# Edges loaded first, node tables and head weights dealt out between the turns of a sort

## The chip, the cores and the metric

The kernel runs on one core of one Trainium2 chip. The metric is the device time of one execution, in microseconds (us), as the median over runs. The profile shows one execution, with rows for TensorE (PE, and PEld for its weight loads), VectorE (DVE), ScalarE (ACT), GpSimd (POOL) and SyncE (SP, which here only issues DMA transfers).

## The reference

Two layers of a graph network over 3125 nodes of 256 features and 53125 edges, in float32. Only the first layer's first half and the transfers of the rest are touched.

```python
xn = _layernorm(x, axis=-1)
x = x + _L0_gnn_ref(xn, W, a_self, a_neigh, bias, edge_weight, src, dst) + _L0_mix_ref(xn[None], ...)[0]
x = x + _L0_ffn_ref(_layernorm(x)[None], ...)[0]          # half the nodes, picked by a score
xn = _layernorm(x, axis=-1)
x = x + _L1_gnn_ref(xn, edge_index, ...) + _L1_mix_ref(xn[None], ...)[0]   # two graph convolutions
x = x + _L1_ffn_ref(_layernorm(x)[None], ...)[0]          # 16 experts, two for each node
# _L0_gnn_ref, per head h of 4:
feats = einsum('nf,hfo->hno', x, W); s_self = feats.a_self; s_neigh = feats.a_neigh
e = leaky_relu(s_self[edge_row] + s_neigh[edge_col]) * adj_val
alpha = softmax of e over the edges of one row
out = relu(sum over the edges of alpha * feats[edge_col] + bias)
# _L0_mix_ref, per head h of 8: random-feature attention with phi of queries and keys
phi(u) = exp(u @ proj.T - |u|^2 / 2) / 16 + eps;  kv = phi_k^T v;  attn = phi_q kv / (phi_q . sum phi_k)
```

## The kernel before

**Stages.** The program is a chain of blocks; at the end of a block all engines wait for one another. The nodes are 25 tiles of 125 lines. In order: `constants` makes identity matrices and zeros, loads x into `b.x` and the three graph weights with their attention vectors, extends each weight by its products with the vectors (`gw`, 24 DVE instructions) and stores it; `make_keys` loads the edges (`raw`: source and target as 127 lines of 416 and a last line of 293) and their weights, and makes sort keys of tile, place and parity; `sort_keys` sorts two lists of 128 x 512 keys; `decode_keys` turns them back into edges; `norm_tables` (which 0) makes the LayerNorm of x, the table of graph features `table[0]` in DRAM, the transposed nodes `xts` and the scores split into three bfloat16 parts; `mix0_keys` is the keys half of the attention; `listed_edges` lists the edges with their weights; then come the graph's aggregation with `mix0_queries`, a load of x again (`xin`), `edge_mean`, the feed-forward part, the tables of the second layer (`norm_tables` and `mean_tables`, same helper), two more graphs, the experts, and a last normalization that stores the output.

**The sort.** DVE does compare-and-exchange steps along the free dimension. Steps between partitions need a turn: for each of the two lists PE transposes four blocks of 128 x 128 into PSUM and ACT copies them back; 14 turns in all, numbered from 0, the the first after DVE's first phases. The order on PE and ACT is written out by hand; the list `ready` holds for each transposition how many DVE instructions it waits for.

**Head weights.** `HeadWeights` loads Wk, Wq, Wv (transposed) and Wo, 8.4 MB, in `make_keys` after the edges (`heads.load`, L1715), multiplies the key weights with the projection on PE in `make_keys` and the query and value weights in `sort_keys`, in units of one product and its copy by ACT. `heads.vector` (L1805 on) splits a key bias on DVE at the end of the sort, then `heads.store` stores 8.4 MB on SP.

**Records.** An edge's weight lies in a table `records` in DRAM, in 440 columns. POOL gathers it by indirect DMA, one instruction for each column (L639), into a ring of six sets of eight columns; DVE picks the wanted entries, a half set at a time, in two pieces, `hold` and `take` (L651 to L663). The first four sets are gathered in `norm_tables`, the others in `mix0_keys`. There DVE does one piece for each of the 200 items (head and tile) and the rest in a loop after the last item:

```python
if i < len(items):
    (records.take if i % 2 else records.hold)(v, i // 2)
...
for half in range(len(items) // 2, 2 * SETS):
    records.hold(v, half)
    records.take(v, half)
```

**Transfers.** All loads and stores above are issued by SP in the order of the text. Node arrays move as 125 lines, edges as 127, weights as 128.

## Time and profile before

| what | value |
|---|---|
| median of 3 runs | 5988.0 us (5987.91 to 6004.67) |
| profiled execution | 5989.58 us, span 5987.9 us, mean granted PE clock .82 |
| busy | PE 4147.9 us (69%), DVE 3123.5 (52%), POOL 2004.4 (33%), ACT 1264.4 (21%) |
| constants | 0 to 43.9 us |
| make_keys | 43.9 to 111.3 |
| sort_keys | 111.3 to 340.4 |
| decode_keys | 340.4 to 367.3 |
| norm_tables 0 | 367.3 to 438.9 |
| mix0_keys | 438.9 to 1136.3 |
| listed_edges, graph 0 and mix0_queries | 1136.3 to 2286.5 |
| load of xin | 2286.5 to 2320.8 |
| the rest | 2320.8 to 5987.9 |

Since each stage is a block, the table's lines add up to the span; the share of busy time over the whole span is a mean over stages with different limits.

### The profile page before, as it was taken

The numbers are of one execution on the slowest core, as the hardware profiler recorded it, in microseconds if no ns is written. First come the engines' busy times: TensorE is split into PE (matmuls) and PEld (weight loads), VectorE is DVE, ScalarE is ACT, GpSimd is POOL, SyncE is SP. The second block draws the span as 40 slices with busy tenths as digits, with TensorE's granted clock in tenths as the row PEclk, the third lists the DMA queues.
The fourth block names the chain that finished last, engine by engine and source line by source line (L and its number), as shares of the span: only waits on it lengthen the run. The fifth ranks groups of instructions, "written<-read, shape, count | busy, mean of one in ns | idle before, by whom it ended". The sixth has DMA issues, their size and how long they took to land. (4 is left out here: it accounts for less than half of the span.)

```text
span 5987.9 us, 60816 instructions
## 1 busy us (share of the span) xinstructions
PE 4147.9 (69%) x16735; PEld 2351.3 (39%) x16736; DVE 3123.5 (52%) x6600; ACT 1264.4 (21%) x3632; POOL 2004.4 (33%) x1961
## 2 busy tenths in 40 slices
PE   3139999698999992367898555558766666632882
PEld 2124555345555551255444322234333333321550
DVE  5843333356666664556688554454455544442225
ACT  1112333101222220121002333320122222220220
POOL 0035566300555550000003666621244444403004
PEclk9569999799999996678999777676678777756995
DMA  3023111342222230000440222234222122213112
GB/s 107 0 98 102 53 52 50 86 156 75 76 78 79 84 71 29 2 27 10 146 143 21 83 83 83 85 86 141 80 64 64 55 59 64 57 57 112 51 49 66
DMA packets 205304, 431.32 MB, mean 72 GB/s; under 512 B 50861, under 2 KB 122865, under 8 KB 204506
## 3 DMA queue, kind: packets, MB, share of 16 engines
q0 software_dynamic: 90240, 214.88, 13.6%
q1 hardware_dynamic: 114776, 213.00, 10.7%
q8 instruction: 132, 2.16, 0.2%
q14 instruction: 156, 1.28, 0.1%
HBM read 382.71 MB, written 44.90 MB: 71 GB/s over the span
## 5 line engine op out<-in xcount | busy, mean ns | idle before, releaser
L1558 PE MATMUL ps<-arena 128*125 128x260 f32 (+1 forms) x2640 | 884.2, 465 | 484.6 <-DVE arena L1521 255.2
L1497 POOL DMA_INDIRECT arena<-table,low x880 | 870.1, 989 | 809.2 <-ACT arena L1578 447.4
L1521 DVE TENSOR_TENSOR arena<-arena,ps 125x260 f32 (+1 forms) x1320 | 558.3, 423 | 682.6 <-remote 245.8
L1558 PEld LDWEIGHTS ps<-arena 128*125 128x125 f32 x2640 | 497.0, 215 | 860.0 <-issue 508.6
L1497 POOL DMA_INDIRECT arena<-table,pack x440 | 454.9, 1034 | 672.6 <-DVE arena L1535 512.5
L639 POOL DMA_INDIRECT records_got<-records,pack x440 | 433.2, 984 | 617.2 <-POOLq L493 322.3
L1576 ACT ACTIVATE arena<-arena,ex 128x64 f32<-128x64 f32 (+1 forms) x1320 | 408.0, 388 | 373.1 <-PE ps L1558 184.8
L1921 PE MATMUL ps<-w,xts 128*125 128x512 f32 x800 | 399.7, 622 | 0.0
L1297 PE MATMUL ps<-arena 100*128 100x512 f32 (+1 forms) x496 | 296.7, 682 | 26.5 <-DVE arena L1246 26.0
L801 PE MATMUL ps<-ident,rows 125*128 125x125 f32 x150 | 35.1, 420 | 329.8 <-DVE rows L775 200.3
L1970 DVE SCALAR_TENSOR_TENSOR shift<-sq,offset 125x1 f32<-125x1 f32 x200 | 31.9, 160 | 422.5 <-ACT junk L1946 329.0
L1277 PE MATMUL ps<-arena,nbr 125*100 125x512 bf16 (+1 forms) x990 | 223.0, 456 | 42.1 <-DVE arena L1246 24.9
L732 POOL TENSOR_TENSOR root<-mean,half 125x25 f32<-125x25 f32 x7 | 30.3, 4329 | 652.7 <-DVE mean L727 652.7
L2734 DVE TENSOR_TENSOR room<-ps,room 128x1000 f32<-128x1000 f32 (+3 forms) x130 | 149.8, 1152 | 187.9 <-remote 137.3
L1235 DVE TENSOR_SCALAR arena<-arena,line 125x512 bf16<-125x512 bf16 (+1 forms) x248 | 98.4, 397 | 281.9 <-DMA arena<-edge_rows 158.7
L2106 PE MATMUL ps<-kvo,phi 128*125 128x257 f32 x800 | 212.5, 388 | 23.1 <-DVE x L2149 21.7
L1530 DVE TENSOR_TENSOR arena<-row_no,lane 128x500 f32<-128x500 f32 x330 | 222.0, 673 | 0.1
L1535 DVE TENSOR_TENSOR arena<-arena,ex 128x1024 f32<-128x1024 f32 (+1 forms) x220 | 209.7, 953 | 0.0
L1929 PE MATMUL ps<-xn,phi 125*128 125x257 f32 x800 | 207.5, 382 | 0.0
L2084 PE MATMUL ps<-xts,w 128*128 128x500 f32 (+1 forms) x448 | 191.9, 551 | 9.8 <-DMA w<-wp_q 9.8
L1929 PEld LDWEIGHTS ps<-xn,phi 125*128 125x128 f32 x800 | 152.9, 191 | 108.3 <-issue 96.6
L1921 PEld LDWEIGHTS ps<-w,xts 128*125 128x125 f32 x800 | 134.4, 187 | 143.0 <-issue 143.0
(436 smaller groups left out, 6941.7 us busy)
## 6 DMA issues: line engine op xcount, KB each, us to landing
arena<-edge_rows SPq DMA_DIRECT2D x88, 640.0 KB
arena<-edge_rows SPq DMA_DIRECT2D x54, 512.0 KB
arena<-edge_rows SPq DMA_DIRECT2D x44, 500.0 KB
w<-in_moe_w SPq DMA_DIRECT2D x32, 512.0 KB
arena<-table,low POOLq DMA_INDIRECT x880
sorted_rows<-zeros SPq DMA_DIRECT2D x1, 8250.0 KB
xin<-sorted_rows SPq DMA_DIRECT2D x64, 128.0 KB, 2.0
made<-yo SPq DMA_DIRECT2D x64, 128.0 KB
```

The costliest lines, as they stand in the source:

```text
L639: pool.indirect_dma_start(self.got[:, s % self.RING, j].rearrange("p c f -> p (c f)"), None, self.b.records[:, :], bass.IndirectOffsetOnAx ...
L1277: last = e.matmul(ps[n * span:(n + 1) * span, self.picks[s % len(self.picks)], :], lhsT=self.nbr3[:, m, :], rhs=self.hot_n[:, s % 2, n * P ...
L1297: e.matmul(ps[:, self.sum_bank, :], lhsT=self.fold[:, 124 - 4 * at:252 - 4 * at], rhs=self.picked[:, q % 2, :], start=at == 0, stop=at == ...
L1497: p.indirect_dma_start(self.got[:, s % RING, j, :], None, self.table[:, :], bass.IndirectOffsetOnAxis(ap=self.g["nbr"][:, k:k + 1], axis=0 ...
L1521: v.tensor_tensor(acc_k, acc_k, ps[0:ROWS, self.bank(k), 0:width], ALU.add).then_inc(self.dve_acc, 1)
L1530: v.tensor_tensor(self.sel[:, i], b.row_no[:, 0:ROWS].unsqueeze(1).to_broadcast([128, 4, ROWS]), g["lane"][:, k0:k0 + 4].unsqueeze(2).to_b ...
L1535: v.tensor_tensor(self.msg[:, i, 0:some, 0:D].rearrange("p j (h f) -> p j h f", h=heads), self.got[:, s % RING, 4 * m:4 * m + some, :].rea ...
L1558: e.matmul(ps[0:ROWS, self.bank(4 * u + j), 0:width], lhsT=self.sel[:, u % 3, j, :], rhs=self.msg[:, u % 3, j, :], start=True, stop=True). ...
L1576: a.activation(self.msg[:, n % 3, j, h * wide:(h + 1) * wide], self.got[:, s % RING, 4 * m + j, h * wide:(h + 1) * wide], ACT.Copy, scale= ...
L1921: last = e.matmul(ps[0:ROWS, i % 2, :], lhsT=xts[:, k, rows], rhs=w[:, h % 2, k, :], start=False, stop=k == 1)
L1929: last = e.matmul(ps[:, 2 + m, 0:D + 1], lhsT=phi[:, (i - 2) % 3, 128 * m:128 * m + 128], rhs=xn[:, t, :], start=t == 0, stop=t == TILES - 1)
L2106: last = e.matmul(ps[0:ROWS, 3, 0:D + 1], lhsT=phi[:, r % 2, m, i * ROWS:(i + 1) * ROWS], rhs=kvo[:, 2 * h + m, :], start=m == 0, stop=m == 1)
```

## The change

The constants' work is no block of its own any more. Its DVE and POOL parts stand in `make_keys`: the small ones first, the weights' products (`const.weights`) at the end of DVE's stream. Its stores of zeros and weights go behind the head loads in the sort. SP now loads the edges first, x directly into `xn` second, the graph weights third; the head loads move into the sort. There is no load of x into `b.x`.

A class `FirstTables` takes the place of `norm_tables` 0. In `make_keys` ACT sums x and its squared deviations, 25 instructions each (`sums`, L263 to L272), and POOL makes the root. In the sort, ACT normalizes a tile, PE transposes it and multiplies it with `gw`, and ACT copies the results; `rows` has room for five tiles, so that tile u waits for the store of tile u − 5. The split of the scores into three parts (`split`) stands on DVE in `listed_edges`.

In the sort, PE and ACT do `units_ahead(turn)` units ahead of a turn: 27 of the tables and five of the heads ahead of turn 0, four ahead of an even one, none to two ahead of an odd one. `heads.vector` moves to the middle of the sort. The head weights lie in memory of `kvo`, `x` and `wvt`.

All 440 gathers stand in `mix0_keys`, and its pieces are spread over the 200 items. Transfers of 125 or 127 lines are split into 112 lines (`BULK`) and the rest: edges, edge weights, x, `xin`, the broadcast `every` of the feed-forward part, table stores of the second layer and the output. The 25 stores of `FirstTables`, the zeros and `sorted_rows` are not split.

```diff
+BULK = 112
+PARTS = (slice(0, BULK), slice(BULK, ROWS))
...
+    def store(self, sp):
+        for t in range(TILES):
+            sp.wait_ge(self.act_r, t + 1)
+            sp.dma_start(self.table[0:ROWS, t, :], self.rows[:, t % GROUP, :]).then_inc(self.stored[t % GROUP], 16)
...
+    def scalar(self, a):
+        xn, ps = self.xn, self.b.ps
+        a.wait_ge(self.pool_root, 2)
+        for t in range(TILES + 2):
+            if t < TILES:
+                a.activation(xn[:, t, 0:D], xn[:, t, 0:D], ACT.Identity, scale=self.root[:, t:t + 1], bias=self.shift[:, t:t + 1]).then_inc(self.act_n, 1)
+            u = t - 1
+            if 0 <= u < TILES:
+                a.wait_ge(self.pe_t, u + 1)
+                a.activation(self.xts[:, :, u * ROWS:(u + 1) * ROWS], ps[:, u % 2, 0:2 * ROWS].rearrange("p (k n) -> p k n", k=2),
+                             ACT.Copy).then_inc(self.act_x, 1)
+            u = t - 2
+            if 0 <= u < TILES:
+                a.wait_ge(self.pe_p, u + 1)
+                if u >= GROUP:
+                    a.wait_ge(self.stored[u % GROUP], 16 * (u // GROUP))
...
-                sp.dma_start(raw[0:127, i, :], src[0:127 * ECOLS].rearrange("(p c) -> p c", c=ECOLS)).then_inc(loaded, 16)
+                for some in (slice(0, BULK), slice(BULK, 127)):
+                    sp.dma_start(raw[some, i, :], src[0:127 * ECOLS].rearrange("(p c) -> p c", c=ECOLS)[some]).then_inc(loaded, 16)
...
-            heads.load(sp)
+            first.load(sp)
+            const.load(sp)
...
+def units_ahead(turn):
+
+    if turn == 0:
+        return TILES + 2 + 5
+    return 4 if turn % 2 == 0 else (turn + 1) // 6
...
@@ sort_keys, DVE, SP and PE
             for k in range(10, 17):
+                if k == 13:
+                    heads.vector(v)
                 turn()
...
-            heads.vector(v)
...
         def _(sp):
+            heads.load(sp)
+            const.store(sp)
+            first.store(sp)
             heads.store(sp)
+            sp.wait_ge(const.stored, 128)
+            first.landed(sp)
...
-            heads.tensor(e, ("q",), True)
+            work = chain(first.tensor(e), heads.tensor(e))
             for i, (pl, count, which) in enumerate(ready):
+                if i % 2 == 0:
+                    for _ in islice(work, units_ahead(i // 2)):
+                        pass
+                if i == 0:
+                    e.wait_ge(first.act_x, TILES)
+                    e.wait_ge(first.act_r, TILES)
                 e.wait_ge(dve_did, count)
...
@@ mix0_keys, DVE
+            def pieces_due(i):
+
+                return max(0, min(i - lead, len(items) - lead)) * (4 * SETS) // (len(items) - lead)
...
-                if i < len(items):
-                    (records.take if i % 2 else records.hold)(v, i // 2)
+                while piece < pieces_due(i):
+                    (records.take if piece % 2 else records.hold)(v, piece // 2)
+                    piece += 1
```

SP at the program's start, before: the graph weights and their vectors, x, zeros, and only then the edges (`raw`).

```order
8 L149 DMA vectors<-in_L_gnn_a_dst 128x256
9 L149 DMA vectors<-in_L_gnn_a_src 128x256
10 L150 DMA x<-in_x 125x25x256
11 L153 DMA table<-zeros 125x256
...
17 L158 DMA graph_weights<-gw 128x528 x2
...
21 L353 DMA raw<-in_src 127x416
22 L354 DMA raw<-in_src 1x293
23 L353 DMA raw<-in_dst 127x416
24 L354 DMA raw<-in_dst 1x293
25 L356 DMA weight<-in_edge_weight 127x416
26 L357 DMA weight<-in_edge_weight 1x293
```

The same place after the change:

```order
1 L503 DMA raw<-in_src 112x416
2 L503 DMA raw<-in_src 15x416
3 L504 DMA raw<-in_src 1x293
4 L503 DMA raw<-in_dst 112x416
5 L503 DMA raw<-in_dst 15x416
6 L504 DMA raw<-in_dst 1x293
7 L507 DMA weight<-in_edge_weight 112x416
8 L507 DMA weight<-in_edge_weight 15x416
9 L508 DMA weight<-in_edge_weight 1x293
10 L232 DMA xn<-in_x 112x25x256
11 L232 DMA xn<-in_x 13x25x256
21 L512 DMA records<-rec 128x832
```

The edges moved from the twelfth load and later to the first six; x stands behind them, and no stores stand between them and the end of `make_keys`.

PE in `make_keys` and the sort up to the first turn, before: key-head products (`wt` with `projt`), the count over `least`, the query heads, eight pairs of value heads (one pair shown), and the transpositions of the first turn (`keys`).

```order
2 L1747 MATMUL ps<-projt,wt 128x256 x32
3 L1754 MATMUL ps<-projt,column 8x256 x2
4 L345 MATMUL ps<-least,ones 128x52
...
7 L1747 MATMUL ps<-projt,wt 128x256 x32
8 L1758 MATMUL ps<-column,projt 128x8 x4
9 L1768 MATMUL ps<-wo,wvt 128x256 x4
10 L1773 MATMUL ps<-wo,column 1x256 x2
...
25 L476 MATMUL ps<-ident,keys_1_41 128x128 x4
26 L476 MATMUL ps<-ident,keys_1_43 128x128 x4
27 L476 MATMUL ps<-ident,keys_1_41 128x128 x4
28 L476 MATMUL ps<-ident,keys_1_43 128x128 x4
```

The same stretch after the change:

```order
2 L494 MATMUL ps<-least,ones 128x52
...
5 L304 MATMUL ps<-ident,xn 128x125 x4
6 L314 MATMUL ps<-gw,xts 125x264 x2
7 L304 MATMUL ps<-ident,xn 128x125 x2
8 L314 MATMUL ps<-gw,xts 125x264 x2
...
52 L314 MATMUL ps<-gw,xts 125x264 x4
53 L1929 MATMUL ps<-projt,wt 128x256 x20
54 L647 MATMUL ps<-ident,keys_1_36 128x128 x4
55 L647 MATMUL ps<-ident,keys_1_38 128x128 x4
56 L647 MATMUL ps<-ident,keys_1_36 128x128 x4
```

The key-head products moved from ahead of the count to behind 25 node tiles (L304 the transposition, L314 the product) in the sort; the transpositions of the first turn stand behind both.

SP in the sort, before: it holds the stores of the heads alone.

```order
39 L1821 DMA query_column<-in_bq_columns 128x16
40 L1823 DMA key_bias<-parts 8x3x512
41 L1825 DMA wp_k<-wt 128x4096
42 L1827 DMA wp_q<-wt 128x4096
43 L1829 DMA wvo<-wvt 128x4096
44 L1830 DMA bvo<-bvo 1x2048
```

After the change:

```order
26 L1903 DMA wt<-in_Wk_T 128x16x256
31 L1906 DMA wvt<-in_Wv_T 128x16x256
32 L1907 DMA x<-in_L_mix_Wo 128x16x256
33 L160 DMA table<-zeros 125x256
34 L161 DMA table<-zeros 26x3x256
...
40 L165 DMA graph_weights<-gw 128x516
41 L237 DMA table<-rows 125x256 x25
42 L2007 DMA query_column<-in_bq_columns 128x16
44 L2011 DMA wp_k<-wt 128x4096
```

The head loads (L1903 to L1907) and the stores of zeros now stand ahead of the 25 stores of table rows, which stand ahead of the stores of the heads.

## Rows read from the trace of the kernel before

**Rows 1.** Windows by stage (sort, node tables, keys half): each engine's busy us, PE clock, DMA share, GB/s.

```profile
111.30:340.40 229.10, 67.44 (x280) 49.72 (x280) 193.54 (x607) 29.45 (x53) 0.00 (x0) 0.59 0.07 28
367.30:438.90 71.60, 30.72 (x150) 24.12 (x150) 30.46 (x83) 16.59 (x50) 38.05 (x33) 0.74 0.25 78
438.90:1136.30 697.40, 663.22 (x1947) 339.73 (x1947) 231.96 (x567) 194.61 (x616) 399.45 (x408) 0.97 0.24 62
```

**Rows 2.** Windows: 128-line stores, a 125-line load, the feed-forward behind its broadcast; same columns.

```profile
324.00:339.00 15.00, 0.00 (x0) 0.00 (x0) 0.00 (x0) 0.00 (x0) 0.00 (x0) 0.50 1.00 421
2290.00:2318.00 28.00, 0.00 (x0) 0.00 (x0) 0.00 (x0) 0.00 (x0) 0.00 (x0) 0.50 0.33 110
2636.00:2786.00 150.00, 146.82 (x627) 117.50 (x625) 104.03 (x171) 32.05 (x62) 0.00 (x0) 1.00 0.00 0
```

**Rows 3.** Timeline of DVE, start and keys: start us, us, instruction, idle before, releaser.

```profile
11.00 0.42 DVE L177 TENSOR_TENSOR prod<-gw,vectors 128x256 f32<-128x256 f32 x1 [9.21 <-DMA vectors<-in_L_gnn_a_src]
...
20.11 0.42 DVE L179 TENSOR_REDUCE gw<-prod 128x1 f32<-128x256 f32 x1
...
64.70 0.59 DVE L304 TENSOR_SCALAR tile<-raw 128x832 int32<-128x832 int32 x1 [17.88 <-DMA raw<-in_dst]
...
104.81 0.21 DVE L322 COPY total<-ps 128x52 f32<-128x52 f32 x1 [10.51 <-PE ps L345]
...
111.36 0.39 DVE L406 SCALAR_TENSOR_TENSOR keys<-keys 128x128 f32<-128x128 f32 x1 [0.56 <-PEq L254]
```

**Rows 4.** Timeline of SP's queue at the program's start, last of its nine loads.

```profile
4.92 0.43 SPq L149 DMA_DIRECT2D vectors<-in_L_gnn_a_src  x1
```

**Rows 5.** Page, part 5: POOL's power, all seven together (mean 4329 ns).

```profile
L732 POOL TENSOR_TENSOR root<-mean,half 125x25 f32<-125x25 f32 x7 | 30.3, 4329 | 652.7 <-DVE mean L727 652.7
```

**Rows 6.** Timeline of ACT and DVE in the sort: a head unit, first turn, last work.

```profile
118.80 0.60 ACT L1788 ACTIVATE wt<-ps 128x512 f32<-128x512 f32 x1 [1.13 <-PE ps L1747]
...
177.07 0.39 DVE L406 SCALAR_TENSOR_TENSOR keys<-keys 128x128 f32<-128x128 f32 x1 [1.24 <-ACT keys L484]
...
320.50 0.41 DVE L1808 CAST parts<-rows 8x512 bf16<-8x512 f32 x1
...
340.43 0.06 DVE L528 MEMSET ext<- 110x4 f32 x1 [17.19 <-PEq L368]
```

**Rows 7.** Timeline of PE in the node tables: one tile's product early, two later.

```profile
399.75 2.09 PE L963 MATMUL ps<-gw,xts 128*125 128x264 f32 x4
...
416.27 1.05 PE L963 MATMUL ps<-gw,xts 128*125 128x264 f32 x4
...
417.38 1.05 PE L963 MATMUL ps<-gw,xts 128*125 128x264 f32 x4
```

**Rows 8.** Timeline of POOL, PE, DVE and ACT where the keys half starts.

```profile
452.34 1.98 PE L1921 MATMUL ps<-w,xts 128*125 128x512 f32 x4
...
458.28 0.95 POOL L639 DMA_INDIRECT records_got<-records,pack  x1 [0.30 <-issue]
...
471.85 7.44 POOL L639 DMA_INDIRECT records_got<-records,pack  x1 [0.31 <-issue]
...
460.53 0.43 DVE L1963 TENSOR_SCALAR column_sums<-ps 128x257 f32<-128x257 f32 x1 [21.56 <-remote]
...
461.96 0.38 ACT L1946 ACTIVATE junk<-ps 125x256 f32<-125x256 f32 x1 [30.42 <-remote]
```

**Rows 9.** Timeline of DVE at the keys half's end: last product instruction, last piece.

```profile
1114.25 0.87 DVE L1989 SCALAR_TENSOR_TENSOR kvo<-bvo,gram,ps 128x256 f32<-128x256 f32 x2 [3.53 <-PE ps L1903]
...
1132.23 0.69 DVE L663 TENSOR_REDUCE listed<-records_found 128x8 f32<-128x512 f32 x1
```

**Rows 10.** Timeline of DVE and SP at three seams.

```profile
2320.77 0.26 DVE L1638 TENSOR_SCALAR inv<-arena 125x100 f32<-125x100 f32 x1 [34.13 <-PEq L1675]
...
2866.26 0.50 DVE L2430 MEMSET room<- 125x528 f32 x1 [5.11 <-PEq L936]
...
5980.64 0.27 SPq L853 DMA_DIRECT2D out_x<-x  x1
```

More of the change, by code:

```diff
@@ L242, in sort_edges, with make_keys @@
         with ExitStack() as c2:
-            heads = HeadWeights(b, c2)
-            make_keys(b, buf, own, low, parity, heads)
-            at = sort_keys(b, buf, parity, heads)
+            heads = HeadWeights(b, c2, kvo)
+            const.streams(c2, heads.wvt)
+            first.streams(c2, const)
+            make_keys(b, buf, own, low, parity, const, first)
+            at = sort_keys(b, buf, parity, heads, const, first)
         decode_keys(b, plans, [buf[pl][at] for pl in range(2)])
-def make_keys(b, buf, own, low, parity, heads):
+def make_keys(b, buf, own, low, parity, const, first):
     nc, ps = b.nc, b.ps
@@ L335, in _ @@
                 step(v.tensor_scalar(in_pairs(buf[pl][0][:], 1)[1], in_pairs(buf[pl][0][:], 1)[1], -1.0, None, ALU.mult))
+            const.weights(v)
         @block.scalar
         def _(a):
[L339 removed]
+            first.sums(a)
         @block.tensor
         def _(e):
[L343 removed]
+            e.wait_ge(const.dve_did, 1)
             e.wait_ge(dve_did, at["counted"])
[L345 removed]
+            e.matmul(ps[:, 7, 0:2 * SLOTS], lhsT=b.ones[:], rhs=least[:].rearrange("p a t -> p (a t)"), start=True,
                      stop=True).then_inc(pe_did, 1)
@@ L477, in _ @@
                 last_one.then_inc(pe_did, 1)
+            for _ in work:
+                pass
         @block.scalar
         def _(a):
-            heads.scalar(a, ("q",), True)
+            work = chain(first.scalar(a), heads.scalar(a))
             for i, (pl, count, which) in enumerate(ready):
+                if i % 2 == 0:
+                    for _ in islice(work, units_ahead(i // 2)):
+                        pass
                 a.wait_ge(pe_did, i + 1)
                 a.activation(buf[pl][1 - which][:], ps[:, i % 4, :], ACT.Copy).then_inc(act_did, 1)
+            for _ in work:
+                pass
     assert at[0] == at[1]
@@ L986, in _ @@
                 sp.wait_ge(act_r, (g + 1) * GROUP)
-                sp.dma_start(table[0:ROWS, g * GROUP:(g + 1) * GROUP, :], rows[:, g % 2, :, 0:D]).then_inc(stored[g % 2], 16)
+                for some in PARTS:
+                    sp.dma_start(table[some, g * GROUP:(g + 1) * GROUP, :], rows[some, g % 2, :, 0:D]).then_inc(stored[g % 2], 16)
             for i in range(2):
-                sp.wait_ge(stored[i], 16 * ((GROUPS + 1 - i) // 2))
+                sp.wait_ge(stored[i], 32 * ((GROUPS + 1 - i) // 2))
         if pool:
@@ L1990, in _ @@
                                                in1=ps[:, 5, m * D:(m + 1) * D], op0=ALU.mult, op1=ALU.add).then_inc(dve_kvo, 1)
-            for half in range(len(items) // 2, 2 * SETS):
-                records.hold(v, half)
-                records.take(v, half)
 def query_groups():
@@ L2248, in _ @@
             sp.wait_ge(stored, 16)
-            sp.dma_start(every[:], broadcast(weights_row, ROWS)).then_inc(every_came, 16)
+            for some in PARTS:
+                sp.dma_start(every[some], broadcast(weights_row, some.stop - some.start)).then_inc(every_came, 16)
         @block.gpsimd
@@ L3350, in program @@
                         xin = arena.take([ROWS, TILES, D])
-                        load(b, [(bias[:], broadcast(b.ins["L0_gnn_bias"], ROWS)), (xin, b.ins["x"].rearrange("(t p) d -> p t d", p=ROWS))])
+                        load(b, [(bias[:], broadcast(b.ins["L0_gnn_bias"], ROWS)), *((xin[some], b.ins["x"].rearrange("(t p) d -> p t d", p=ROWS)[some]) for some in PARTS)])
                         edge_mean(b, graph.sums.acc, HG, bias[:], xin)
```

340 lines of the change are left out of this document (222 added, 118 removed).

## The prediction

> **What bounds the kernel now.** I read the stage windows first, then the engines' rows at the seams between stages, because a seam is where one engine's wait is everybody's wait. Every stage is a block that all engines leave together, so the time is a sum of stages. In the sort DVE is the bound and PE and ACT mostly rest; in the keys half of the mix PE is (663.22 of 697.40 us busy) [rows 1]. Between the two stands a stage of 71.6 us, the node tables, in which no engine is busy for more than 38.05 us [rows 1].
>
> The second view is the transfers. A 125-line load keeps .33 of the 16 DMA engines busy (110 GB/s), 128-line stores all of them (421 GB/s) [rows 2]. The reader is to see that narrow loads stand alone on the path at four places: DVE waits 17.88 us for the edges until 64.70 [rows 3], 34.13 us for x until 2320.77, and some microseconds for stores at the ends of two stages and of the program [rows 10].
>
> **The change part by part.** The sum is made against the profiled execution: span 5987.9, its own time 5989.58; the median shown is 5988.0, so span and median are the same within 0.1 us and one number serves.
>
> *Start.* Before, `constants` runs to 43.9; then the edges are loaded and DVE gets them at 64.70 [rows 3]. After, the edges are the first six issues. SP now issues one load in about .45 us, and the last of its first nine was issued at 4.92 [rows 4]; DVE's first multiply on that data began at 11.00 [rows 3], so a load needs at most 11.00 − 4.92 − .43 = 5.65 us from issue to use, with nine loads of 1.2 MB before it. The six edge loads carry .35 MB. I take first issue 2.0 (it still waits for two memsets), six issues of about .3, 3.6 to land: edges at 7.3, bounds 6 to 10. From there DVE's own work is unchanged: 64.70 to 94.30 (104.81 less its 10.51 wait) is 29.6 us; the wait for PE goes, since PE's counting matmul no longer stands behind key-head matmuls that need loads; 104.81 to 110.80 (111.36 less .56) is 6.0 [rows 3]. Added at the end of that stream are the 24 weight instructions, 11.00 to 20.53, 9.5 us [rows 3]; before they ran in a stage that waited for other things. The block change costs .56. So the sort begins at 7.3 + 29.6 + 6.0 + 9.5 + .6 = 53.0 instead of 111.36: **−58.4**. What covers the new ACT work: 50 accumulating passes over x of .38 [rows 8] and a read-out, .48 by estimate, are 24 us from x's landing near 18, so 42, and POOL's power at 4.33 [rows 5] ends near 47. DVE ends at 52; 5 us are to spare, and if x came 10 us later, 5 would be lost.
>
> *Sort, first turn.* PE and ACT now make 25 node tiles and five key-head units before the first transposition, where before they made 25 head units. DVE has 177.07 − 111.36 = 65.7 us of own work up to there [rows 3, 6], of which 1.24 is the turn itself. The tiles start at once, but tile 5 must wait until tile 0's 125-line store has landed, and that store stands on SP behind 8.4 MB of head loads (four of 128x16x256 in float32), at 421 GB/s 20 us [rows 2], and behind eight small stores of together 1.2 MB, part of them 125 lines wide (some 5 us); with its own landing and the issues I take 33 us (27 to 37). Twenty tiles follow at about 1.2 us: PE's products stand 1.11 apart at full clock [rows 7], and a 128 KB store at 110 GB/s needs 1.16. Then a ramp of 3 us, and five units of 1.73 (.60 and 1.13 idle [rows 6]). 33 + 24 + 3 + 8.7 + 1 = 69.5: DVE is late by **+4**, bounds 0 and 12. Behind the waiting PE stand all transpositions, and DVE waits for them.
>
> *Sort, later turns.* Even turns carry four units, about 3.7 + 3 x 1.73 = 8.9 us, under 12 to 13 us of DVE columns work: 0. The heads' 2.7 us of DVE work (320.50 to 323.24 [rows 6]) moves from the end into a turn's wait of 1.24: **−1.2**. The stage's tail, 17.19 us in which DVE waits while SP stores 8.4 MB of head products [rows 6], goes, since those stores are issued while DVE still sorts; .6 for the block change stays: **−16.6**.
>
> *Node tables.* The stage of 71.6 us [rows 1] is gone: **−71.6**. Its 32 of 440 record gathers go to the next stage. Its 11 small DVE splits (under 2.5 us) move to a block where DVE would wait for the edge-row store anyway: 0, at most .5.
>
> *Records.* Spreading the pieces evenly takes away the ten halves that run after the last product's instruction, 1115.12 to 1132.92: **−17.8** [rows 9].
>
> *Wider transfers.* The x load of 3.2 MB at 34.13 us falls to its size at up to 421 GB/s [rows 2], 8 to 10 us, plus latency, near 15: **−19**. The two stores at the ends of later table stages (idle 5.11 before the next block) and the last output store (5980.64 to 5987.9, 7.3 us) [rows 10] carry 0.64 MB, 5.8 us at 110 GB/s and 1.6 to 2.0 wide: **−2.5, −2.5, −2.9**, of which fixed latency leaves the rest. The broadcast in the feed-forward part is worth nothing: PE is busy 146.82 of the 150 us behind it [rows 2] and does not wait for it.
>
> Sum: −58.4 + 4 − 1.2 − 16.6 − 71.6 − 17.8 − 19 − 7.9 = −188.5, so 5987.9 − 188.5 = 5799, **5800 us**.
>
> **The rivals.**
>
> A. TensorE stays at its lower clock in the first turn. At the lower level (1.2 GHz) four passes of a tile's product took 2.09 us, 1.05 at the higher [rows 7]; with its transpositions a tile would take 2.65, and units would take about 3.5. Tile 5 at 33, twenty tiles at 2.65 and five units at 3.5 give 104, some 35 later than the sum: **5835**. For it: the sort's mean granted clock is .59 [rows 1], and in the changed kernel PE has done almost nothing before. Against: in the node tables PE began at the lower clock and was granted the higher 16 us later at the latest, with the same instructions [rows 7]. By the Trainium skill ("TensorE: Matmul & The Clock Gate", "What's actually happening") the throttled level is the default and activity releases it; the trace agrees, with 2.09 us early and 1.05 later in the same loop.
>
> B. A 112-line transfer is no wider than one of 125. No 112-line row exists here; the nearest are 125 lines at .33 and 128 at 1.00 [rows 2]. At .33 the 26.9 of the last part is lost and x lands near 42, ACT's sums at 66 and the sort's start some 15 later: −188.5 + 26.9 + 15, **5841**. The Trainium skill ("DMA: Bandwidth & Descriptors", "Why a DMA increments its semaphore by 16 and not by 1") has a transfer use the largest number of engines up to 16 that divides its slowest dimension, which gives 5 for 125 and 16 for 112 or 128. The rows agree for 125 and 128 (.33 and 1.00), and by that rule B fails.
>
> C. The next stage stalls longer at its start. In it DVE and ACT wait until 460.53 and 461.96 for something the profile only calls remote, though PE was through with the column sums before its products began at 452.34; both resume 1.3 to 2.7 us after POOL's run of 16 gathers ends at 459.23 [rows 8]. Now 48 gathers (six sets of eight) of 1.256 us run without a pause from the stage's start. If the gathers are the cause, the stall ends near 61 us into the stage and not 22: +39, **5839**. Against: later runs of 16 gathers lie beside a PE busy throughout, so the coupling may be chance.
>
> D. Slower than before: the gathers become the bound of that stage. All 440 lie there now; at 1.256 each they need 553 us under the 675 from the stage's start to its last product instruction [rows 1, 9], but one took 7.44 beside a long DVE instruction [rows 8]. They bind from 675 / 440 = 1.53 us each, and the whole gain is lost from 1.96 (440 x 1.96 = 862, against 675 + 188): slower than **5988**, at 2.2 each 6090. Nothing but that one row is near.
>
> E. Further gain: that stall of 8 us vanishes, since its cause was the stage before, and the first turn is not late: 5788.
>
> **How the numbers follow.** The sum as it stands .53 (its own range 5790 to 5815), A .15, B .04, C .17, D .02, E .09. The range runs from 5778 (E with every bound low) to 5842, which takes in B and C; above lie D and A with C. A measurement of this kernel can tell from no change what exceeds .3%, 18 us. Faster: all but D and some unknown, .96; within it .01; slower .03.
>
> **What would show it.** The edges used near 7 us; the sort begun near 53 and its first turn's first DVE instruction near 122; x's load at a DMA share near 1.0; no idle of 17 us before the decoding; the keys half of the mix begun near 295 and ended with no piece of records behind its last product; x's load before the edge mean at 15 us; 4.4 us behind the last output instruction. A later sort start means that x or the sums were late; a first turn at 160 means A; DVE idle until 60 us into the mix means C. The prediction is wrong if stores and loads that now share the sort's time delay what DVE needs there.

## The result and the profile after

The changed kernel takes 5929.8 us in the median of 8 runs (5913.6 to 5936.1), the kernel before on the same chip 5988.7 (5966.7 to 6004.7): a ratio of .990, 95% interval .988 to .992. It is faster by 59 us. Predicted were 5800 us, a gain of 188, and a range that began at 5778 and ended at 5842. The time lies above it.

The profiled execution of after took 5950.8 us (span 5949.1), longer than any of these eight. The stages below are read from it, and their sum is compared with the span of before, 5987.9; so they add up to a gain of 38.8 us where the medians have 59.

The seams came as forecast. Timeline of after, DVE, at the edges' first use, the sort's first instruction, the end of its first turn and the decoding, which answer to [rows 3, 6], at the end of the keys half [rows 9] and behind x's load [rows 10]:

```profile
6.48 0.59 DVE L451 TENSOR_SCALAR tile<-raw 128x832 int32<-128x832 int32 x1
...
53.42 0.39 DVE L565 SCALAR_TENSOR_TENSOR keys<-keys 128x128 f32<-128x128 f32 x1 [1.69 <-PEq L398]
...
122.52 0.40 DVE L565 SCALAR_TENSOR_TENSOR keys<-keys 128x128 f32<-128x128 f32 x1 [4.64 <-ACT keys L660]
...
266.34 0.06 DVE L706 MEMSET ext<- 110x4 f32 x1 [0.35 <-PEq L527]
...
1075.19 0.87 DVE L2182 SCALAR_TENSOR_TENSOR kvo<-bvo,gram,ps 128x256 f32<-128x256 f32 x2 [3.53 <-PE ps L2089]
1079.45 0.39 DVE L867 CAST pack<-listed 128x440 int32<-128x440 f32 x1 [3.38 <-PEq L3583]
...
2262.18 0.26 DVE L1819 TENSOR_SCALAR inv<-arena 125x100 f32<-125x100 f32 x1 [24.21 <-PEq L1856]
```

The edges are used at 6.48, the sort begins at 53.42 and its first turn ends 69.1 later (65.7 before). The 17.19 us ahead of the decoding are .35. No piece of the records is left behind the last product (1075.19). x's load still holds DVE for 24.21.

Windows of after, for the sort, the keys half and x's load, which answer to [rows 1, 2] (columns as there):

```profile
53.42:266.34 212.92, 121.66 (x498) 89.79 (x498) 193.49 (x607) 63.79 (x162) 0.00 (x0) 0.77 0.26 92
293.29:1079.45 786.16, 695.41 (x1946) 350.66 (x1947) 232.22 (x567) 192.97 (x616) 423.33 (x440) 0.93 0.22 58
2240.00:2250.00 10.00, 0.00 (x0) 0.00 (x0) 0.00 (x0) 0.00 (x0) 0.00 (x0) 0.51 0.95 204
```

The keys half begins at 293.29, 145.6 earlier than before (438.89; predicted 143.8). And it is **88.8 us longer**: 786.16 against 697.40 [rows 1], although its tail of 17.8 went. PE does the same matmuls in it, but idles for 91 us (786.16 − 695.41) where it idled for 34, and is busy for 32 us more (695.41 against 663.22) at a mean granted clock of .93 instead of .97.

So the gain is given back stage by stage like this (us, after minus before; the stages lie between the first instructions of each):

| stretch | predicted | measured |
|---|---|---|
| start to keys half | -143.8 | -145.6 |
| keys half of the mix | -17.8 | +88.8 |
| first graph and queries | 0 | +8.2 |
| x's load, edge mean, score | -19 | -8.2 |
| feed-forward, tables, second graph | -5.0 | -14.0 |
| third graph to the end | -2.9 | +31.9 |
| all | -188.5 | -38.8 |

Two lines miss by much: the keys half by 106.6 us, the third graph's stretch by some 35. Of the first, some 13 us belong to this one execution: two kernels below that leave the keys half as it is (experiments 8 and 11) show 773.1 and 772.5 us for it.

**Where the keys half loses.** Timeline of after at its start, PE, ACT and POOL (L2107 makes an item's product, L2132 squares it, L817 is a record gather); it answers to [rows 8]:

```profile
307.05 1.98 PE L2107 MATMUL ps<-w,xts 128*125 128x512 f32 x4
309.32 1.98 PE L2107 MATMUL ps<-w,xts 128*125 128x512 f32 x4
318.76 0.68 PE L2105 MATMUL ps<-bias,onesb 3*125 3x512 bf16 x1 [7.46 <-issue]
319.38 3.78 PE L2107 MATMUL ps<-w,xts 128*125 128x512 f32 x4
...
317.46 0.38 ACT L2132 ACTIVATE junk<-ps 125x256 f32<-125x256 f32 x1 [45.60 <-remote]
...
330.06 0.38 ACT L2132 ACTIVATE junk<-ps 125x256 f32<-125x256 f32 x1 [11.35 <-remote]
...
344.06 0.38 ACT L2132 ACTIVATE junk<-ps 125x256 f32<-125x256 f32 x1 [12.82 <-issue]
...
361.56 0.38 ACT L2132 ACTIVATE junk<-ps 125x256 f32<-125x256 f32 x1 [16.32 <-remote]
...
352.94 0.94 POOL L817 DMA_INDIRECT records_got<-records,pack  x1 [0.30 <-issue]
385.03 0.94 POOL L817 DMA_INDIRECT records_got<-records,pack  x1 [31.14 <-DVE records_found L834]
```

PE's first two products end at 309.0 and 311.3. ACT, which waits for nothing else, squares the first at 317.46 and the second at 330.06. The third ends near 323.2 and is squared at 344.06. These products stand for 8 to 21 us before ACT hears of them, while ACT and DVE answer each other in .2 to .3 us as ever. POOL issues 48 gathers without a pause from 293.98 to 353.88; some 8 us later the news flows again, item by item. Here item 5 is squared at 369.44, 76 us after the stage's start; before it was 40 (478.9 − 438.9).

It recurs. ACT's waits in the keys half of after (line waited for: us in total, times, longest):

```profile
ACT junk L2132 <- PE ps L2107: 305.7, 137, 5.8
ACT junk L2132 <- remote: 191.7, 30, 45.6
ACT junk L2132 <- issue: 52.0, 17, 12.8
```

In before "remote" stood for 4 waits and 43.0 us. The timelines of POOL and ACT show one pattern behind it. A run is a stretch of gathers .3 us apart. After the first 48, the gathers of after come in 21 runs of 16 and 7 of 8; before they came in 45 of 8 and 5 of 16, two of these ahead of the stage. In a run of 16 the first late item stands 10 to 18 us into it, sometimes one is let through in it, and the last is squared 0 to 3 us behind its end. In runs of 8 no item comes later than at a change of head, once in 25 items (4.9 us behind the one before), but for one item at 5.4 us right behind such a stall. Two windows of after, and one of before:

```profile
400.00:450.00 50.00, 45.24 (x122) 21.69 (x122) 15.23 (x38) 12.32 (x39) 31.85 (x33) 0.95 0.16 44
500.00:550.00 50.00, 44.44 (x122) 21.67 (x122) 14.74 (x37) 12.79 (x41) 30.10 (x32) 0.91 0.16 43
```

```profile
550.00:600.00 50.00, 50.00 (x151) 25.66 (x149) 17.02 (x44) 15.48 (x50) 29.84 (x31) 1.00 0.21 59
```

POOL makes as many gathers in 50 us here as there (31 to 33), and PE stands still in one and not in the other. Only their grouping differs. An item costs 3.135 us where nothing stalls; what the items from the sixth on need above that (their excess) is 20.2 us before, of which some 15 are the seven changes of head (25 items with one of them take 80.55 us, 2.2 more than 25 times 3.135), and 90.3 after (77.3 and 78.7 in experiments 8 and 11).

The grouping comes from the even pace itself. A set of eight gathers takes some 10 us. Before, DVE did one piece per item and freed a set every four items, 12.5 us. Now it does 1.134 per item, a set in 11.06 us on average, after three items (9.4) or four in turn: where the next set comes free before the last one has run out, POOL goes on without a pause.

### The profile page after: what moved, and what is told of

The parts are those of the page before. It is cut to its first block and busy times, and to the rows that moved or that the text cites. A ratio compares the mean times of both kernels' runs of the same rounds, so it can differ in the third digit from the quotient of the medians.

```text
span 5949.1 us, 60846 instructions
## 1 busy us (share of the span) xinstructions
PE 4189.5 (70%) x16735; PEld 2364.0 (40%) x16736; DVE 3095.1 (52%) x6529; ACT 1299.4 (22%) x3784; POOL 1991.4 (33%) x1962
## 3 DMA queue, kind: packets, MB, share of 16 engines
q0 software_dynamic: 90240, 214.88, 13.7%
## 5 line engine op out<-in xcount | busy, mean ns | idle before, releaser
L817 POOL DMA_INDIRECT records_got<-records,pack x440 | 423.3, 962 | 535.5 <-POOLq L671 240.9
L2107 PE MATMUL ps<-w,xts 128*125 128x512 f32 x800 | 419.9, 649 | 0.0
L2107 PEld LDWEIGHTS ps<-w,xts 128*125 128x125 f32 x800 | 139.7, 195 | 151.7 <-issue 151.7
```

Of the source, the lines that this page charges most:

```text
L817: pool.indirect_dma_start(self.got[:, s % self.RING, j].rearrange("p c f -> p (c f)"), None, self.b.records[:, :], bass.IndirectOffsetOnAx ...
L2107: last = e.matmul(ps[0:ROWS, i % 2, :], lhsT=xts[:, k, rows], rhs=w[:, h % 2, k, :], start=False, stop=k == 1)
```

## The experiments

**Theory G:** while POOL issues indirect gathers without a pause for much longer than the 10 us of a run of eight, the news that PE has finished a product reaches ACT and DVE late, often only when the run is over; a short pause lets it through. **Rivals:** it is the density of gathers or their bytes; it is POOL being busy; it is the depth of the queue between PE and ACT; the loss lies in the wider transfers. Excess and runs of gathers are counted in the profile of each kernel; pauses of less than .9 us do not end a run. A profile is one execution and lies up to 29 us from its kernel's median (experiment 1: 5872.0 against 5900.6), so stage times tell where time went, and ratios of medians tell how much.

**1. The old pace, all else changed.** Pieces one per item again, the rest in a loop behind:

```diff
-                while piece < pieces_due(i):
-                    (records.take if piece % 2 else records.hold)(v, piece // 2)
-                    piece += 1
+                if i < len(items):
+                    (records.take if i % 2 else records.hold)(v, i // 2)
...
+            for half in range(len(items) // 2, 2 * SETS):
+                records.hold(v, half)
+                records.take(v, half)
```

> The changed kernel with the records' pieces paced as before: one for each item, the rest in a loop after the last item. Theory G (gather runs): while POOL issues gathers without a pause for more than some 13 us, the other engines learn of PE's finished products only when the run ends; in the changed kernel a set of 8 gathers is released every 3 or 4 items, so two sets join to a run of 16 (20 us), in the kernel before every 4 items, so that 2.5 us of pause stand behind each 8. G expects no stall after the first 75 us of the keys half: about 55 us less there, 18 us more for the loop behind, the stage at about 750 us instead of 786, the kernel at about 5893 us. Rival M (memory or PE itself: the keys half is slower because its tiles lie elsewhere now, or because the stage ahead of it is gone) expects the stalls to stay and 18 us more: the stage at 804, the kernel at about 5948.

Ratio .983 (.982 to .985), 5900.6 us beside 6000.4 for before on that chip: undoing the even pace wins some 40 us beyond the change (.983 against .990). The keys half takes 734.6, its tail included; excess 16.9; 48 runs of 8 and one of 56 at the start, from 293.7 to 363.7, behind which item 5 is squared at 373.6. So the recurring stalls belong to the pace and the one at the start to the run of the ring's six sets.

**2. Gating the first six sets**, so that no long run stands at the start:

```diff
+            if 0 < s < self.RING:
+                pool.wait_ge(squares, 4 * s - 3)
```

> The changed kernel, with only the first six sets of gathers held back: set 0 at once, set s when item 4s - 3 has been squared (before, all 48 gathers run from the start of the stage). Theory G expects the first items at some 15 us into the stage and regular ones from 25 us on, not from 73: about 45 us less in the first 75 us, the later stalls unchanged, the kernel at about 5885. Rival S (the start is slow because the 8250 KB store of zeros and the loads of the head weights share the DMA engines with it) expects no change, 5930.

Ratio .990 (.988 to .992), 5933.9 us: nothing won. But the profile shows the mechanism twice. Item 5 is squared at 324.7 and not at 369.4, 45 us earlier. Then POOL, which found several sets free at once, made a run of 40 gathers from 364.8 to 414.8. Timeline of ACT there:

```profile
386.69 0.38 ACT L2134 ACTIVATE junk<-ps 125x256 f32<-125x256 f32 x1 [8.91 <-remote]
...
408.39 0.38 ACT L2134 ACTIVATE junk<-ps 125x256 f32<-125x256 f32 x1 [20.53 <-remote]
...
421.01 0.38 ACT L2134 ACTIVATE junk<-ps 125x256 f32<-125x256 f32 x1 [11.42 <-remote]
```

Items that came every 3.13 us from 357.8 to 376.6 now take 10.1, 21.7 and 12.6. The stall went where the run went, and took some 35 us there, far from the stage's start and its loads.

**3. Half sets.** POOL waits for each half set on its own:

```diff
-            if s >= self.RING:
-                pool.wait_ge(self.held, 2 * (s - self.RING + 1))
             for j in range(SET):
+                if s >= self.RING and j % (SET // 2) == 0:
+                    pool.wait_ge(self.held, 2 * (s - self.RING) + 1 + j // (SET // 2))
```

> The changed kernel, in which POOL waits for each half set of the ring, not for a whole one: the same mean density of gathers (.91 of the time), but runs of four with short pauses of 0 to 1.2 us. If short pauses let the held releases through, the stalls after the first 75 us go: about 50 us less, the kernel at about 5880. If what counts is the density, or a pause must be some 2 us long, nothing changes: 5930. The start (48 gathers at once) stays as it is in both cases.

Ratio .989 (.987 to .991), 5927.8 us: a tie with after. The runs are still 12 to 16 long (14 of 12, 9 of 16), and the excess is 60.6. A run of 12 costs less than one of 16, but waiting for four gathers' room does not break a run where DVE is ahead. What the keys half won in the profile (755.0 against 786.2) is not seen in the median: the profiled execution was this kernel's fastest (5902.9), that of after its longest.

**4. Runs of 16 in the kernel before.** The same gathers, pieces and pace as before, but POOL waits for two sets at a time:

```diff
             if s >= self.RING:
-                pool.wait_ge(self.held, 2 * (s - self.RING + 1))
+                pool.wait_ge(self.held, 2 * (s // 2 * 2 + 1 - self.RING + 1))
```

> The kernel before, in which POOL waits for two sets of the ring at a time: the same density as before (.80), but runs of 16 gathers with pauses of 5 us in place of 8 with 2.5. Theory G expects the stalls of the changed kernel to appear here: some 25 runs at 2.3 us each (55 us over the 24 long runs of the changed kernel), the kernel at about 6045 instead of 5988. Rival M, and the rival that density alone counts, expect 5988.

Ratio 1.013 (1.011 to 1.015), 6083.1 against 6000.4: **83 us slower** by one number in one wait. The excess is 105.1, with 27 runs of 16. One run in its timeline, POOL, PE (L1921 an item's product) and ACT (L1946 its square):

```profile
720.16 0.95 POOL L639 DMA_INDIRECT records_got<-records,pack  x1 [9.03 <-DVE records_found L656]
...
739.12 0.95 POOL L639 DMA_INDIRECT records_got<-records,pack  x1 [0.30 <-issue]
...
734.94 1.98 PE L1921 MATMUL ps<-w,xts 128*125 128x512 f32 x4
...
738.08 1.98 PE L1921 MATMUL ps<-w,xts 128*125 128x512 f32 x4
...
744.34 1.29 PE L1929 MATMUL ps<-xn,phi 125*128 125x257 f32 x4 [4.28 <-DVE gram L1984]
...
733.83 0.38 ACT L1946 ACTIVATE junk<-ps 125x256 f32<-125x256 f32 x1 [1.96 <-PE ps L1921]
...
741.79 0.38 ACT L1946 ACTIVATE junk<-ps 125x256 f32<-125x256 f32 x1 [6.79 <-remote]
742.86 0.38 ACT L1946 ACTIVATE junk<-ps 125x256 f32<-125x256 f32 x1
```

The product of 734.94 ends at 736.9 and is squared at 741.79, 4.9 us later, where the one before was squared within .1 us of its end; the next ends at 740.1 and is squared right behind the first, at 742.86. The run of 720.16 to 740.07 had gone on for 16.8 us when the first of them ended, and ACT resumed 1.7 us after the run. Up to 13.7 us into the run items were punctual.

**5. Gating all sets**, after with the old pace from the third item on: set s waits until item 4s − 3 is squared.

```diff
+            if s:
+                pool.wait_ge(squares, min(4 * s - 3, 197))
...
+                if 2 <= i < len(items):
+                    (records.take if i % 2 else records.hold)(v, i // 2 - 1)
```

> The changed kernel with the records' pieces one for each item from item 2 on and the rest behind the last item, and every set of gathers released by the items: set s when item 4s - 3 has been squared, so that no run is longer than 8 gathers (10 us) with 2.5 us behind it, at the start too; the last five sets run in one go beside the last three items. Theory G expects the start of the first run (some 45 us less up to item 5) together with the steady pace of the second (about 3.14 us an item), paid for by 25 to 40 us behind the last item, since POOL is nowhere ahead: the keys half ends some 690 us after its start instead of 786, the kernel about 90 us below the changed one, near .975 of the kernel before. If the start stall comes from something else, it stays and the kernel is near .983 as with the old pace alone.

Ratio .980 (.978 to .982), 5874.2 us. Item 5 at 325.2, excess 17.0; the keys half takes 713.9, because POOL ends 42 us after the last item (992.4 against 950.3) and DVE's rest of the pieces follows. With runs of 8 the stalls are gone. Against the expectation one longer run stands at the start: three sets joined to 24 gathers (309.77 to 345.79), of which one took 6.61 us (at 318.90). Items are punctual in it up to 340.65, and one is late: it is squared at 348.38, 2.6 us behind the run's end.

**6. The same with POOL kept busy**: behind each set a memset of 2048 elements in each line, so that POOL hardly rests between sets.

```diff
+            if s:
+                pool.wait_ge(self.idle, s)
+            pool.memset(self.busy[:], 0.0).then_inc(self.idle, 1)
```

> The run before, with POOL kept busy in its pauses by a memset of 2048 elements into a scratch tile behind each set of gathers. Theory G in the form that gathers hold back the releases expects no change of the items' pace, within 10 us of the run before. If a POOL busy with anything does it, the runs of 8 gathers join and the stalls of the changed kernel return: about 55 to 70 us more.

Ratio .982 (.980 to .984), 5882.3 us, excess 14.6; a memset takes 1.8 us (718.80, 1.82) and leaves .9 of each pause. What holds the news is the gathers and not that POOL is at work.

**7. A deeper queue.** PE may run four items ahead and not two, with four banks for products and five buffers for phi:

```diff
-                    if i >= 2:
-                        e.wait_ge(act_exp, i - 1)
+                    if i >= 4:
+                        e.wait_ge(act_exp, i - 3)
```

> The changed kernel in which PE runs four items ahead instead of two (four PSUM banks for an item's product, five buffers for its features); the pace of gathers and pieces is as in the changed kernel. Theory G: a hold lasts 5 to 9 us, four items are 12.5 us, so PE works through it: the items behind the first 75 us lose 20 us to stalls and not 90, the kernel some 60 us below the changed one, near .980 of the kernel before. If it is PE that stands still during a run of gathers, and not the news of its work, nothing is gained: .990.

Ratio .990 (.988 to .992), 5927.7 us, where .980 was expected: a miss. The keys half is 33 us shorter in the profile (753.0, excess 64.3, 18 runs of 16 and 3 of 24), but the median did not follow; the profiled execution was again the kernel's fastest (5911.3). A buffer of two items more, 6.3 us, covers part of each stall, and of the start some 9 us (item 5 is squared 67.6 us into the stage and not 76.2).

**8. The late transfers whole again**, each in one piece of 125 lines (the stores and loads of [rows 10] and the broadcast):

```diff
-                for some in PARTS:
+                for some in (slice(0, ROWS),):
```

> The changed kernel with the later transfers whole again (xin, the broadcast of the feed-forward part, the table stores of the second layer, the output); the edges and x at the start stay split. By the rows of the changed kernel the load of xin costs 9.9 us more, the stores at the two table stages 3.0 each, the output 2.9, the broadcast nothing: 19 us more, near .993 of the kernel before. My first sum had 26.9 for these.

Ratio .995 (.994 to .997), 5962.8 us. Against after's .990 that is some 32 us. Of these the stages in which the transfers stand show 14 (335.6 against 325.9, 245.4 against 241.5) and the end of the program 3; the rest lies in stages that differ as much from profile to profile. So the wider transfers gain something and are not where the gain went.

**9. A pause inside the pair.** Experiment 4, in which the second set of a pair first waits until the first one's gathers have landed:

```diff
+            if s % 2:
+                pool.wait_ge(self.came[(s - 1) % self.RING], ((s - 1) // self.RING + 1) * (SET * 16))
```

> The kernel before with two sets of the ring released at a time, as in the run that was 83 us slower, but with the second set of each pair waiting until the first has landed: a pause of 1.7 us (the last landing stands 1.55 us behind the end of a run) in the middle of 16. Theory G, with a landed set as what lets the held news through, expects the stalls to vanish: near 1.000 of the kernel before. If the pause must be longer (2.5 us were seen to do), or if it is the pairing itself that costs, it stays at 1.013.

Ratio 1.000 (.998 to 1.001), 5984.3 us: of the 83 us of experiment 4 all are back. 53 runs of 8 and one of 16, excess 18.4. The timeline of POOL at such a pause, and of ACT around it:

```profile
720.50 0.95 POOL L641 DMA_INDIRECT records_got<-records,pack  x1 [0.30 <-issue]
723.77 1.44 POOL L641 DMA_INDIRECT records_got<-records,pack  x1 [2.31 <-DMA records_got<-records,pack]
...
722.64 0.38 ACT L1948 ACTIVATE junk<-ps 125x256 f32<-125x256 f32 x1 [1.96 <-PE ps L1923]
...
727.50 0.39 ACT L1948 ACTIVATE junk<-ps 125x256 f32<-125x256 f32 x1 [3.69 <-PE ps L1923]
```

Sixteen gathers with 2.3 us in their middle (2.3 in most pairs, and not the 1.7 expected) cost nothing, with the same bytes and at a higher density: 16 of them every 25.5 us, where experiment 4 has 16 every 28.8. That tells the run from the density. Between two pairs there is no such wait, and once room was free already: only .68 us lie between two sets there, which makes a run of 16 from 492.38 to 513.04. POOL, PE and ACT in it:

```profile
502.94 0.95 POOL L641 DMA_INDIRECT records_got<-records,pack  x1 [0.68 <-issue]
...
508.32 1.98 PE L1923 MATMUL ps<-w,xts 128*125 128x512 f32 x4
...
515.04 0.38 ACT L1948 ACTIVATE junk<-ps 125x256 f32<-125x256 f32 x1 [5.91 <-remote]
```

The product that ends at 510.3 is squared 4.7 us later, 2.0 behind the run's end: the one stall of this kind in the stage, in its one run of 16.

**10. The pause in after.** Each set waits until the last one has landed, the second set also until the first item is squared; the pieces run at 20 per 19 items from the third item on:

```diff
+            if s == 1:
+                pool.wait_ge(squares, 1)
+            if s:
+                pool.wait_ge(self.came[(s - 1) % self.RING], ((s - 1) // self.RING + 1) * (SET * 16))
...
-                return max(0, min(i - lead, len(items) - lead)) * (4 * SETS) // (len(items) - lead)
+                return max(0, i - lead) * 20 // 19
```

> The changed kernel, in which every set of gathers of the records waits until the set ahead of it has landed (set 1 also until the first item is squared), with pieces at 20 for 19 items and the rest behind. A set then takes some 11.8 us, 55 sets some 650 us. If 1.7 us of pause are enough, the items keep 3.14 us from item 5 on and the keys half takes some 680 us instead of 786: about 105 us below the changed kernel, near .973 of the kernel before. If not, stalls of 4 to 9 us come back and it lies between .980 and .990.

Ratio .976 (.973 to .978), 5842.7 us: 86 us less than after by the ratios. The keys half takes 684.1, with 55 runs of 8 and pauses of 1.8 to 1.9 us between most of them. The gathers are denser than in after (16 in 23.6 us, there in 25.5). Since the pace of the pieces changed too (1.053 per item for 1.134), the 86 us belong to both edits together; experiment 9 has the pause alone. Windows of this kernel at its start, beside those of after; PE's busy time is the second number:

```profile
320.00:340.00 20.00, 18.00 (x51) 8.83 (x52) 10.27 (x16) 5.10 (x16) 13.06 (x9) 1.00 0.41 139
340.00:360.00 20.00, 20.00 (x61) 9.90 (x59) 6.58 (x17) 6.60 (x21) 9.50 (x10) 1.00 0.43 145
```

```profile
320.00:340.00 20.00, 10.09 (x17) 4.25 (x15) 0.16 (x1) 0.95 (x3) 15.12 (x17) 0.67 0.48 158
340.00:360.00 20.00, 5.05 (x9) 2.23 (x9) 0.16 (x1) 0.95 (x3) 10.53 (x12) 0.59 0.44 149
```

With the pause PE makes 112 matmuls in these 40 us, without it 26. In the stall PE mostly stands still and its granted clock falls to .59: the product at 319.38 takes 3.78 us and not 1.98, near the lower of its two levels (1.2 and 2.4 GHz), and that deepens the stall.

**11. The pause in the graphs alone.** The three graphs' aggregations gather in sets of eight too. After, with the one wait in their loop and not in the records':

```diff
+            if s:
+                p.wait_ge(self.gathered[(s - 1) % RING], ((s - 1) // RING + 1) * (SET * 16))
```

> The changed kernel with the same wait in the gathers of the three graphs alone: a set of 8 gathers of node rows waits until the set ahead has landed. In the changed kernel these run in groups of 16 and 24, and DVE's waits that the profile calls remote are 96 us in the second graph and 288 us in the third. Theory G expects most of the latter to go, of which the stage keeps what is not taken over by the next wait: I guess 60 us in all (20 to 150), near .980 of the kernel before. If the graphs are bound by the gathers themselves, the added 1.7 us for each of 165 sets cost up to 100 us, 1.005.

Ratio .960 (.958 to .963), 5747.9 us. The third graph's stretch falls from 1999.4 to 1792.6 us, the first graph's (with the queries) from 1158.5 to 1136.9; the second graph's grows from 1143.9 to 1184.4, so there the added waits cost more than they win. DVE's waits in the third graph's stretch, first of after, then of this kernel:

```profile
DVE arena L1702 <- remote: 168.6, 22, 18.3
...
DVE room L2925 <- remote: 123.0, 12, 22.6
```

```profile
DVE room L2927 <- remote: 54.4, 15, 7.1
...
DVE arena L1704 <- remote: 38.7, 17, 5.7
```

The two waits that had been put down to something remote lose 198.5 us together, the stretch 206.8. In the graph's part of it after has 16 runs of 16 and 7 of 24, this kernel 53 of 8. The same sign lay there all along: in before these two waits are 125.5 and 137.3 us.

**12. Both pauses.**

> Both waits together: each set of gathers, of the records and of the node rows of all three graphs, waits until the set ahead of it has landed; pieces of the records at 20 for 19 items. Theory G expects the two gains to add, since they lie in different stages: .9755 + .9601 - .9899 = .946 of the kernel before, near 5660 us. If the stages behind the keys half only shift their waits, it ends between .946 and .960.

Its edits are those of experiments 10 and 11. Ratio .940 (.937 to .942), 5684.9 us beside 6052.2 on that chip: faster than both kernels, and slightly more than the sum of the two (.976 and .960 against after's .990 would give .946).

## Why the prediction was wrong

- **Start (−58.4), first turn (+4), later turns, tail, node tables: right in sum.** The keys half begins 145.6 us earlier, 143.8 were forecast. The edges came at 6.48 (7.3), the sort began at 53.42 (53.0), the first turn was late by 3.4 (4). That 53.0 was met is in part luck. ACT had x at 25.32 and not near 18, so the sums and not DVE's stream, which ended at 51.73, set the sort's start; the early edges made up for it. The first turn came about as said, though its terms add up to 69.7 and not to 69.5: tile 5 waited for a store until 88.09, 34.7 us into the sort (33), and the other tiles followed some 1.2 us apart. POOL's last work ahead of the sort, and ACT at tile 5:

```profile
52.83 0.24 POOL L248 TENSOR_TENSOR ft_shift<-ft_minus,ft_root 125x25 f32<-125x25 f32 x1
...
88.09 0.18 ACT L291 ACTIVATE left<-ps 125x8 f32<-125x8 f32 x1 [23.89 <-DMA table<-rows]
```

  Rival A did not happen: behind this pause a tile's product takes 1.97 us at 89.55 and 1.06 from 93.54 on, and the granted clock is 1.00 from 100 to 110.
- **Records (−17.8): the step that failed.** The prediction took away the ten halves behind the last product and let the rest of the keys half stand: "Spreading the pieces evenly takes away the ten halves". They went, but the even spread joined POOL's sets into runs of 16, and the stage became 88.8 us longer, 106.6 off the forecast. It priced pieces on DVE and did not ask what their pace does to the gathers on POOL: that effect stood at nothing without a reason. Of the 88.8 us, some 36 are the start (rival C) and some 70 the excess of the later items, less the tail that went. Experiment 1 undoes the pace: the excess falls from 90.3 to 16.9. Experiments 4 and 9 make the loss in the kernel before, and take it away again.
- **Rival C: the mechanism was right and its place too narrow.** It gave 39 us for a stall at the stage's start. The profile shows item 5 squared some 36 us later in its stage than before (76 against 40), as C had it. The rival was given .17 since "later runs of 16 gathers lie beside a PE busy throughout". Before had three runs of 16 in this stage, all in its first 81 us; the two later ones were read as evidence against, by PE's busy share alone, while three items beside them took 5.0 to 5.7 us and not 3.135. Rivals D and E did not happen either: the gathers took .94 us each and ended at 1011.9, 63 us ahead of the last product instruction, and the stall at the start grew.
- **Wider transfers: width right, size wrong.** Rival B did not happen: the 112-line load shows a share of .95 where the 125-line one had .33, as the Trainium skill has it ("DMA: Bandwidth & Descriptors", "Why a DMA increments its semaphore by 16 and not by 1"). But the term of −19 measured −9.9 (34.13 to 24.21). It took the 421 GB/s of 128-line stores [rows 2] for a load that moves in packets of 1 KB (3284 with the bias) and ran at 204 GB/s; and SP needed 9.13 us to issue the first part, so that the 13 lines were issued only at 2248.1. SP's row of after:

```profile
2238.99 9.13 SPq L1863 DMA_DIRECT2D arena<-in_x  x1
```

  The stores at seams did what was said: 2.08 and 2.77 us of idle are left of 5.11 and 5.73, and 4.35 of 7.3 behind the last store.
- **The third graph's stretch (+31.9 for −2.9): not foreseen.** It is 1967.5 us before and 1951 and 1971 in experiments 9 and 4, which start from before, and 1983 to 2005 in the profiles of after and of experiments 1 to 3, 5 to 8 and 10. Experiment 11 shows that the same remedy works there: 93.1 of 291.6 us are left of the two waits. Why the stretch takes 15 to 38 us more in the changed kernel, though nothing in that loop was changed, was not settled.

Also open: by which path gathers hold back PE's news. It does not begin as slower work: PE's product takes 1.98 us within a run (738.08) as outside, and where it takes longer, as at 319.38, PE had stood still and its granted clock had fallen. Nor do the gathers' own transfers pile up: in experiment 9 a set had landed within 2.3 us of its last gather. The Trainium skill ("SBUF — State Buffer", "SBUF: two separate sides") has transfers and compute not slow each other at the memory's ports; the trace agrees in so far as PE's product kept its 1.98 us beside the gathers while the clock held, and what came late was word of it. Gathers of fewer bytes were not tried.

## What to carry to other kernels

Look at how indirect gathers are grouped and not only at how many there are: a wait on "remote" that ends within 3 us behind a run of gathers is a sign that the run holds it. A wait for the last set's landing, 1.8 to 2.3 us each time, took back 83 us by itself in experiment 9, won 86 in one stage together with a slower pace of the pieces, and some 180 in three graphs, of which one became 40 us longer. So try it loop by loop. And when a change spreads work evenly over a loop, follow the buffers it frees to the engine that fills them, since an even pace there can be an uneven one here.

## What the hardware showed that was not expected

- PE's finished products are heard of late by ACT and DVE once POOL has issued gathers (.94 us each, .3 apart) for some 10 to 18 us: 4.9 us late in one run of 16 (experiment 4), 21 in the run of 48 (ended 323.2, squared 344.06). A memset in POOL's gaps does not do it (experiment 6), a pause of 2.3 us undoes it and one of .68 us does not (experiment 9); between sets at 1.8 to 1.9 us of pause it does not arise (experiment 10).
- ACT and DVE hear each other at the usual .2 to .3 us in the same stretches.
- A load of 112 lines (2240 to 2250) kept .95 of the 16 DMA engines busy and moved 204 GB/s; the 125-line one kept .33 busy and moved 110: nearly three times the engines, less than twice the bytes.
